# Graph network kernel: which engine fetches how many tiles by columns, and where those fetches stand in a step

## The edit

The second tile that VectorE fetches by columns belongs to group 5 instead of 6. ScalarE fetches two more tiles a turn in layer 0 (groups 4 and 6) and one in layer 1 (group 6), by the same function with `activation(..., Copy)` in place of `tensor_copy`; GpSimd gathers that many fewer. The numbers in a tuple say in which step of the turn each of the eight chunks is copied. VectorE's chunks of a step now follow its other work of that step; ScalarE's follow the ReLU. With four such groups there are four slots in place of two, and the counts of finished batches are read in one load of two registers.

```diff
-VEC_PICKED = ({3: (0, 0, 0, 1, 1, 1, 2, 2), 6: (2, 3, 3, 3, 4, 4, 5, 5)},
-              {3: (0, 0, 0, 1, 1, 1, 2, 2), 6: (2, 3, 3, 3, 4, 4, 5, 5)})
-ACT_PICKED = ({},
-              {})
+VEC_PICKED = ({3: (0, 0, 0, 1, 1, 1, 2, 2), 5: (2, 3, 3, 3, 3, 4, 4, 4)},
+              {3: (0, 0, 0, 1, 1, 1, 2, 2), 5: (2, 3, 3, 3, 3, 4, 4, 4)})
+ACT_PICKED = ({4: (0, 0, 0, 1, 1, 1, 2, 2), 6: (2, 3, 3, 3, 4, 4, 4, 5)},
+              {6: (0, 0, 1, 1, 2, 2, 3, 3)})
...
-        diag = sb("diag", [HALF, 4, HALF])
...
-        final_i = sb("final_i", [P, TURNS + 1], I32)
+        batches_final = sb("batches_final", [1, TURNS, 4], I32)
...
+        diag = y[0:HALF].rearrange("p c d -> p (c d)")[:, 0:4 * HALF].rearrange("p (n h) -> p n h", h=HALF)
...
-                    before = eng.value_load(final_i[0:1, bass.ds(t, 1)], min_val=0, max_val=BATCHES)
-                    after = eng.value_load(final_i[0:1, bass.ds(t + 1, 1)], min_val=0, max_val=BATCHES)
+                    _, (before, after) = nc.values_load_multi_w_load_instructions(
+                        batches_final[:, bass.ds(t, 1), 0:2].rearrange("o t n -> o (t n)"), [eng.engine],
+                        min_val=0, max_val=BATCHES)
...
                 for u in range(RING):       # turn0 of VectorE
-                    pick_columns(dve, dve.tensor_copy, VEC_PICKED, 0, t, u)
                     dve.wait_ge(gathered[u], m * (16 * TILES))
                     dve.wait_ge(attr_up[u], m)
                     add_up(0, u, m)
...
                     if u >= 1:
                         keep_sums(m, u - 1, cols)
+                    pick_columns(dve, dve.tensor_copy, VEC_PICKED, 0, t, u)
...
                     if u + 1 < RING:        # turn1 of VectorE
                         make_hot(t, m, u + 1)
-                    pick_columns(dve, dve.tensor_copy, VEC_PICKED, 1, t, u)
                     dve.wait_ge(gathered[u], m * (16 * TILES))
...
                     if u >= 1:
                         keep_sums(m, u - 1, cols)
+                    pick_columns(dve, dve.tensor_copy, VEC_PICKED, 1, t, u)
```

More of the change, by code:

```diff
@@ L718, in _ @@
             dve.memset(low_behind[:], float(N_PAD))
-            dve.memset(final_i[:], 0)
+            dve.memset(batches_final[:], 0)
             dve.memset(msg[:, :, :, D:D + 1], 1.0)
@@ L763, in _ @@
             dve.wait_ge(dve_setup, 9 + STEPS)
-            dve.tensor_copy(final_i[:, 1:TURNS + 1], n_final[:]).then_inc(windows_known, 1)
+            dve.tensor_copy(batches_final[:, 1:TURNS, 0:1], n_final[0:1, 0:TURNS - 1].unsqueeze(2))
+            dve.tensor_copy(batches_final[:, :, 1:2], n_final[0:1, :].unsqueeze(2)).then_inc(windows_known, 1)
             def make_hot(t, m, u):
```

## The computation

```python
# layer 0
msg = relu(x[src] + edge_attr)                       # edge_attr: 200000 x 64
agg = segment_sum(msg, dst, 12500)
x = layernorm(x + relu(((1 + eps) * x + agg) @ W.T + b))
# layer 1
m = relu(concat([x[src], x[dst], edge_weight]) @ W1 + b1) @ W2 + b2
out = layernorm(x + segment_sum(m, dst, 12500))
```

## Where the time went without the edit

| | us |
|---|---|
| time, median of 3 (lowest, highest) | 3830.89 (3829.22, 3832.43) |
| profiled execution: its time / its span | 3830.0 / 3828.2 |
| POOL busy | 2847.6 (74%) |
| PE busy | 2197.3 (57%) |
| VectorE busy | 1833.7 (48%) |
| ScalarE busy | 863.7 (23%) |

### One profiled run, no edit

One profiled execution on the slowest core, in us unless ns is written; L12 is line 12 of the kernel. 1 busy time (PEld: TensorE's weight loads), 2 busy tenths in 40 slices (PEclk: granted clock), 3 DMA queues, 4 the chain that ended last, 5 costly groups with the idle time before them and its releaser, 6 DMA issues.

```text
span 3828.2 us, 58648 instructions
## 1 busy us (share of the span) xinstructions
PE 2197.3 (57%) x10915; PEld 1824.5 (48%) x10916; DVE 1833.7 (48%) x16345; ACT 863.7 (23%) x986; POOL 2847.6 (74%) x3024
## 2 busy tenths in 40 slices
PE   3555555455455564546456656565655656666576
PEld 2333333333333443334355556555655656655566
DVE  5544545454454455445435444454544545444454
ACT  2101011011111110111133323332333333333332
POOL 7777777777777777777567777777777777777775
PEclk7665665666566566656655655656665655556555
DMA  4222222222222222222132222222322222222232
GB/s 118 61 60 59 60 62 62 57 65 66 56 60 62 64 67 55 64 56 69 32 83 72 72 73 80 72 76 67 81 76 69 79 76 72 76 76 76 63 85 57
DMA packets 239870, 262.14 MB, mean 68 GB/s; under 512 B 135662, under 2 KB 146810, under 8 KB 239490
## 3 DMA queue, kind: packets, MB, share of 16 engines
q0 software_dynamic: 96512, 99.02, 11.9%
q1 hardware_dynamic: 129400, 135.75, 11.9%
q10 hardware_dynamic: 13642, 24.75, 2.1%
HBM read 246.36 MB, written 12.90 MB: 68 GB/s over the span
## 4 chain that ended last, share of the span: by engine, by line
POOL 73%; issue 25%; PE 1%; POOLq 1%; DVE 0%; DMA 0%; ACT 0%; DVEq 0%; ACTq 0%; SPq 0%
POOL gat L412 73%; POOLq L310 0%; PE sum_ps L588 0%; PE z_ps L600 0%; DMA idx<-in_src 0%; POOLq L419 0%; PE wide_ps L641 0%; ACT msg L480 0%; DVE x_b L819 0%; DMA gat<-A_dram,idx 0%; DMA gat<-in_x,idx 0%; DMA B_dram<-AB_b 0%; DVE stats L806 0%; PE z_ps L597 0%; DVE hT L900 0%
## 5 line engine op out<-in xcount | busy, mean ns | idle before, releaser
L412 POOL DMA_INDIRECT gat<-A_dram,idx x1508 | 1423.0, 944 | 490.7 <-issue 490.7
L412 POOL DMA_INDIRECT gat<-in_x,idx x1508 | 1423.6, 944 | 465.6 <-issue 459.3
L588 PE MATMUL sum_ps<-hot,msg 128*64 128x96 f32 (+1 forms) x6272 | 1009.9, 347 | 1170.1 <-ACT msg L480 1155.8
L588 PEld LDWEIGHTS sum_ps<-hot,msg 128*64 128x64 f32 (+1 forms) x6272 | 904.0, 211 | 1345.6 <-ACT msg L480 1328.9
L300 DVE COPY turned<-nodes 64x1 f32 x14336 | 971.3, 149 | 653.5 <-issue 644.5
L667 PE MATMUL z_ps<-B_win,attr 97*128 97x64 f32 x3136 | 612.0, 380 | 204.9 <-ACT attr L537 204.5
L480 ACT ACTIVATE msg<-gat 128x512 f32<-128x512 f32 x392 | 246.8, 630 | 2070.1 <-DVE gat L828 1373.7
L667 PEld LDWEIGHTS z_ps<-B_win,attr 97*128 97x128 f32 x3136 | 596.9, 293 | 221.4 <-issue 202.0
L828 DVE TENSOR_TENSOR gat<-z_ps,gat 128x512 f32<-128x512 f32 x392 | 260.9, 666 | 619.5 <-DMA gat<-A_dram,idx 337.1
L769 DVE TENSOR_TENSOR hot<-dst_rel,wide_ps 128x768 f32<-128x768 f32 x392 | 367.2, 943 | 303.0 <-issue 303.0
L610 PE MATMUL z_ps<-attr,ident 128*128 128x512 f32 (+1 forms) x392 | 309.5, 898 | 20.2 <-issue 20.0
(11 more groups left out here) (81 smaller groups left out, 714.1 us busy)
## 6 DMA issues: line engine op xcount, KB each, us to landing
attr<-in_dst_row SPq DMA_DIRECT2D x196, 384.0 KB, 3.3
attr<-in_ea SPq DMA_DIRECT2D x196, 256.0 KB, 2.7
gat<-in_x,idx POOLq DMA_INDIRECT x1508
gat<-A_dram,idx POOLq DMA_INDIRECT x1508
idx<-in_src SPq DMA_DIRECT2D x395, 4.0 KB
B_win<-B_dram SPq DMA_DIRECT2D x196, 24.0 KB
x_b<-in_x ACTq DMA_DIRECT2D x15, 224.0 KB
x_b<-x_dram ACTq DMA_DIRECT2D x15, 224.0 KB
```

The costliest lines, as they stand in the source:

```text
L412: pool.indirect_dma_start(out=gat[:, u, j * D:(j + 1) * D], out_offset=None, in_=table[:, :], in_offset=bass.IndirectOffsetOnAxis(ap=idx[: ...
L588: mm = pe.matmul(sum_ps[u % 2][0:rows, 0:WIN], msg[:, u, j, 0:rows], hot[:, u, j, :], start=(j == 0), stop=(j == TILES - 1))
```

## A guess before measuring

GpSimd was taken to bound both layers; 84 fewer gathers at 1.25 us each take 105 us off the path, with the other engines keeping up and adding nothing, giving 3726 us, range 3716 to 3758.

## Timing with the edit

Run time went down by 2.3%.

The changed kernel takes 3741.87 us (median of 4, 3740.85 to 3744.34) beside 3830.26 us for the kernel before on the same chip: a ratio of 0.9769, 95% interval 0.9753 to 0.9786, 88 us less. The forecast was 3726 us, 105 us less, with a range of 3716 to 3758. So the kernel is 16 us slower than forecast. The profiled execution's span is 3739.0 us against 3828.2, 89.2 less.

A forecast was written before the change was run, and what follows sets the result against it.

The forecast's parts named there:

- 105 us off the path: GpSimd, both layers: 84 fewer gathers at 1.25 us each leave the path, if the engines taking over the tiles keep up.
- sets the time: Both layers: GpSimd stays the bound, its turn shrinking to 65 us in layer 0 and 66 us in layer 1.
- ScalarE's price: ScalarE's column copies: about 96 ns each, 2.5 us a chunk with loads, 45 us a turn in layer 0 with ReLUs.
- The rival: ScalarE's copy costs 209 ns, its layer 0 turn 84 us, kernel near 4255 us; slower by over 0.2% had chance 0.06.
- the turn of the other engines: Layer 0: VectorE's work plus its share of a batch takes 56 us a turn against GpSimd's 65 us.
- 46 us of work a turn: VectorE, each turn: 33 us for 16 chunks, 46 us with sums and one-hot matrices.
- 11 us for half a batch: VectorE and ScalarE: a batch every second turn holds both some 21 us, which is 11 us a turn.
- the ring: Between GpSimd and the other engines: lets the turns even out, 56 us a turn against GpSimd's 65 us.
- The 21 us: Layer 0: time a batch holds VectorE and ScalarE, read from 1025.59 to about 1047.05 us.
- moving VectorE's chunks changes nothing on the path: VectorE's chunks placed elsewhere within a step: no effect on the path, as GpSimd stays the bound.

## Looking back

### Why the forecast came out 16 us too good

**The main cause of the gain: GpSimd issues 84 gathers fewer and never stands still inside a layer.** That step of the forecast, 105 us off the path, held. One gather costs 0.944 us and a gap of 0.30 us before and after the change; between its first and last gather GpSimd needed 69.9 us less in layer 0 (56 gathers) and 35.1 us less in layer 1 (28), 105.0 us in all. What did not hold is that it sets the time up to the layer's end: in about the last 190 us of each layer the chain that ended last runs through VectorE and TensorE.

**ScalarE's price held.** The forecast was 96 ns a copy, worked out from three ScalarE rows of the kernel before, and 2.5 us a chunk; 16 copies took 1.57 us, 98 ns each, and the loads only 0.38 us. With those copies left out the changed kernel was 93 us below the kernel before instead of 88, and its span 3.5 us shorter. The rival, 209 ns a copy and 4255 us, did not occur. The Trainium skill, "ScalarE: Activation LUTs", section "What ACT_TABLE_LOAD costs", gives an ACTIVATE with immediate scale and bias 186 ns + 0.833 ns a column, with neighbours overlapping by about 93 ns. The trace agrees, with a mean of 186 ns for one column and starts 92 ns apart.

**Mis-sized: the turn of the other engines.** The forecast gave VectorE 46 us of work a turn and 11 us for half a batch, 57 against GpSimd's 65 us, and let the ring even out the rest. By these terms a turn with a batch takes 67 us and one without 46. Measured from sum to sum in layer 0, a turn after a batch took 30.1 + 43.8 = 74 us and one without, when the engines were behind, 54 to 55 us, 64 us on the mean. The terms that were too small: a batch with what surrounds it holds VectorE's sums for 30 us, not 21; a start without a batch costs 11 us, not nothing; and the last step of a turn, from the sum of group 5 to that of group 6, costs 5 us although VectorE has no chunk in it, because the ReLU, the segment sums and the lift follow each other.

The 21 us were also misread. The forecast let the batch end at a row at 1047.05 us; in the timeline of VectorE in the kernel before, that row is already the second chunk of the next turn, and from the last sum of one turn to the first of the next it is 30.3 us:

```profile
1021.05 0.62 DVE L828 TENSOR_TENSOR gat<-z_ps,gat 128x448 f32<-128x448 f32 x1 [7.03 <-DMA gat<-in_x,idx]
...
1043.07 0.95 DVE L769 TENSOR_TENSOR hot<-dst_rel,wide_ps 128x768 f32<-128x768 f32 x1 [3.17 <-issue]
1044.97 1.10 DVE L300 COPY turned<-nodes 64x1 f32 x16 [0.95 <-issue]
...
1051.38 0.69 DVE L828 TENSOR_TENSOR gat<-z_ps,gat 128x512 f32<-128x512 f32 x1 [0.49 <-PE z_ps L610]
```

With 1 us to spare a turn, a single batch is made up for in the next turn: the lag of a turn's last sum behind its last gather goes from 6 to 15 us and back. Two batches in successive turns, as near the end of both layers, raise it to 22 us in layer 0, and that does not drain before the last gather.

**What followed: 15.6 us given back where the layers end.** Layer 0's last sum came 11.8 us after the last gather instead of 2.7, and the crossing, GpSimd's wait between the layers, grew from 31.3 to 41.0 us; the stretch behind layer 1's last gather grew from 23.6 to 29.5 us. The forecast counted nothing for either end. That the time still lies within the forecast's range is partly luck: the turns take 64 of GpSimd's 65.0 us on the mean, and in the old order, at 65.7 us, the same oversight would have cost 77 us more.

**What made the turn long: where VectorE's chunks stand, all behind the sums and packed into five steps.** From its first sum to its last, a turn of layer 0 after a batch took 37.1 us before the change. With the chunks behind the sums and nothing else changed it took 39.3 us; with GpSimd's gathers cut and TensorE's two more lifts as well, but VectorE's steps of before and no copies by ScalarE, 39.5 us; with the new steps, the last of them empty, 44.0 us; and with ScalarE's copies, the changed kernel, 43.8 us. So the packing gives 4.5 us, the order about 2, and in layer 0 ScalarE's copies none; at layer 1's end these copies gave 2.7 of the 5.9 us. The run with VectorE's steps of before and no copies by ScalarE was 104 us below the kernel before on its chip, about the forecast gain of 105 us. Leaving out VectorE's copies instead did it too, 106 us. The packing costs this only in the new order: with the five steps kept, the chunks ahead of the sums and no copies by ScalarE, the inside was 38.8 us and the lag 1.9 us. Not tried is the step table of before with ScalarE's copies in place, where ScalarE would have to fetch group 5; whether it reaches the forecast is open. The smaller parts of the change, the one load of two counts and the reuse of one tile's space, were not tried by themselves either.

**Wrong: "moving VectorE's chunks changes nothing on the path".** With the chunks ahead of a step's waits again and all else as changed, the kernel took 3819.8 us, only 12 us below the kernel before. In that order the three chunks of a turn's first step stand before the sum that ScalarE waits for, so ScalarE's chunks run after them rather than beside them, and TensorE's lift for the last sum waits for those. The engines then need 65.7 us a turn, more than GpSimd's 65.0, the lag at layer 0's end grows to 33 us, the crossing takes 61 us, and GpSimd is left with 3% of the chain that ended last. In the kernel before, the new order made no difference clear of the noise (3833.5 against 3831.4 us), and without ScalarE's copies the old one cost nothing (3733.0 against 3738.5 us). The order matters because a second engine fetches columns behind the same sum.

### What to carry to other kernels

When work is taken off the engine that sets the pace, compare its new turn with the measured period of the others, from an event of one turn to the same event of the next while they are behind, and not with the sum of their busy times. Where the spare time is small, look at the ends of the stages: a backlog that buffers hide inside a stage is paid where the next stage waits for its last result. The chain that ended last shows how far the engine sets the pace: here it left GpSimd in the last tenth of each layer. Two engines that share extra work behind one result should both have it after that result, and the step that is bound by another engine's chain is the place for such work, not the step to leave empty.

### What the runs showed of the hardware

Loading 16 addresses left VectorE idle for 0.97 us between two chunks and ScalarE for 0.38 us, with the same code. One copy of a column is shorter on VectorE (149 ns, starts 61 ns apart in a chunk) than on ScalarE (186 ns, starts 92 ns apart), yet a chunk with its loads comes out at 2.08 us on VectorE and 1.95 us on ScalarE.
